# Softmax values and sums from one product per unit, normalized after a turn of square blocks

**Profiler page.** How to read it: one execution, slowest core, us unless ns; L and a number is a source line. 1 busy time by engine, 2 the same in 40 slices (tenths; PEclk the granted TensorE clock), 3 DMA queues, 4 the chain that set the end, 5 groups by cost and what they waited for, 6 DMA issues and landing times.

```text
span 53.6 us, 1518 instructions; the slowest of 8 cores (52.5 to 53.6 us)
## 1 busy us (share of the span) xinstructions
PE 47.5 (89%) x561; PEld 35.1 (65%) x561; DVE 36.5 (68%) x125; ACT 29.6 (55%) x70; POOL 25.9 (48%) x56
## 2 busy tenths in 40 slices
PE   4999999879999999999999999999999795997400
PEld 2338785657767686765989999999998562633000
DVE  3951679795996095762793878598967857966740
ACT  0760676267499379968799294417298314325300
POOL 5998199501988899918357210000580043263200
PEclk9999999999999999999999999999999999999999
DMA  0597999995100000000000000000000000000011
GB/s 0 165 265 149 248 293 347 342 348 186 43 15 0 0 0 12 0 6 0 12 0 0 0 0 6 0 12 0 0 6 0 0 0 0 0 0 0 0 49 49
DMA packets 1735, 3.42 MB, mean 64 GB/s; under 512 B 192, under 2 KB 1344, under 8 KB 1472
## 3 DMA queue, kind: packets, MB, share of 16 engines
q1 hardware_dynamic: 1440, 3.12, 20.6%
q10 hardware_dynamic: 288, 0.22, 1.3%
HBM read 3.20 MB, written 0.13 MB: 62 GB/s over the span
## 4 chain that ended last, share of the span: by engine, by line
PE 76%; DVE 11%; ACT 4%; issue 3%; POOL 1%; DVEq 0%; ACTq 0%
PE ps L1164 12%; PE ps L1100 9%; PE ps L1220 7%; PE ps L1032 4%; PE ps L1067 4%; PE ps L1035 4%; PE ps L1146 4%; PE ps L1147 3%; PE ps L1072 3%; PE ps L1148 3%; DVE acc L824 3%; PE ps L1229 2%; DVE x L861 1%; PE ps L1076 1%; PE ps L1109 1%
## 5 line engine op out<-in xcount | busy, mean ns | idle before, releaser
L379 POOL TENSOR_TENSOR rstd<-mv,half_neg 128x1 f32<-128x1 f32 (+1 forms) x7 | 4.1, 582 | 14.0 <-DVE mv L670 13.9
L1220 PE MATMUL ps<-const-float32-0.0 128*128 128x512 bf16 x26 | 8.4, 465 | 0.8 <-PEq L1302 0.8
L1164 PE MATMUL ps<-w_sb,h_sb 128*128 128x128 f32 x64 | 8.4, 279 | 0.0
L1164 PEld LDWEIGHTS ps<-w_sb,h_sb 128*128 128x128 f32 x64 | 7.6, 192 | 0.2 <-issue 0.2
L571 ACT ACTIVATE probs<-ps 128x512 f32<-128x512 f32 x10 | 5.6, 596 | 3.0 <-PE ps L1072 2.6
L752 DVE TENSOR_REDUCE neg_max<-ps 128x4 f16<-128x616 f32 x8 | 6.3, 803 | 0.8 <-PE ps L1035 0.6
L824 DVE SCALAR_TENSOR_TENSOR acc<-ps,wx,acc 128x128 f32<-128x128 f32 x14 | 4.9, 351 | 1.6 <-PE ps L1164 1.1
L596 ACT ACTIVATE h_sb<-ps 128x512 f32<-128x512 f32 x8 | 4.7, 592 | 2.2 <-PE ps L1148 2.1
L1146 PE MATMUL ps<-xn_hi,w_hi 128*128 128x128 f16 x32 | 5.7, 219 | 0.0
L1148 PE MATMUL ps<-xn_hi,w_lo 128*128 128x128 f16 x32 | 5.7, 219 | 0.0
L1147 PE MATMUL ps<-xn_lo,w_hi 128*128 128x128 f16 x32 | 5.7, 219 | 0.0
(11 more groups left out here) (207 smaller groups left out, 112.2 us busy)
## 6 DMA issues: line engine op xcount, KB each, us to landing
w_sb<-w SPq DMA_DIRECT2D x2, 1024.0 KB, 10.3
rest_sb<-w_rest SPq DMA_DIRECT2D x1, 263.5 KB, 6.1
ctxw_sb<-w_ctx SPq DMA_DIRECT2D x1, 193.0 KB, 4.9
mask_sb<-mask SPq DMA_DIRECT2D x1, 154.0 KB, 4.2
ctx_wk_sb<-ctx_wk ACTq DMA_DIRECT2D x1, 147.5 KB, 2.9
x_sb<-x SPq DMA_DIRECT2D x1, 128.0 KB, 2.6
out<-x SPq DMA_DIRECT2D x2, 64.0 KB, 1.6
wq<-w_q ACTq DMA_DIRECT2D x1, 64.0 KB, 4.4
```

The costliest lines, as they stand in the source:

```text
L1164: last = nc.tensor.matmul(down_place(s, e), h_sb[:, s, 2 * e + c, :], w2_sb[:, 2 * e + c, :], start=(c == 0), stop=(c == 1))
L1220: nc.tensor.matmul(bank(idle), zero.broadcast_to([P, P]), zero.broadcast_to([P, 4 * P]), start=True, stop=True)
```

**Timings so far.**

| | before |
|---|---|
| time, median of 3 | 55.87 us (55.75 to 55.93) |
| the profiled execution's own time | 55.42 us |
| its span | 53.6 us (cores 52.5 to 53.6) |
| TensorE busy | 47.5 us (89%) |
| VectorE busy | 36.5 us (68%) |
| ScalarE busy | 29.6 us (55%) |
| granted TensorE clock | 0.991 to 1.000 of full speed, by core |
| VectorE row maximum, 128x616 from PSUM | 803 ns each |
| VectorE reciprocal, 128x128 / 128x2 / 128x1 | 956 / 157 / 134 ns each |
| VectorE multiply, 128x128 (L775) | 290 ns each |
| TensorE share of the chain of waits | 76%; VectorE 11%, ScalarE 4% |

**Task.**

```python
def _L0_xattn_ref(query, key, value, mask, Wq, Wk, Wv, Wu, bu):
    B, S, D, H = (2, 256, 128, 16)
    DK = D // H
    scale = DK ** 0.25
    q = jnp.einsum('bsd,hdk->bhsk', query, Wq) / scale
    k = jnp.einsum('bsd,hdk->bhsk', key, Wk) / scale
    v = jnp.einsum('bsd,hdk->bhsk', value, Wv)
    scores = jnp.einsum('bhsk,bhtk->bhst', q, k)
    scores = jnp.where(mask[:, None, :, :] == 0, jnp.float32(-1000000000.0), scores)
    attn = jax.nn.softmax(scores, axis=-1)
    out = jnp.einsum('bhst,bhtk->bhsk', attn, v)
    out = jnp.transpose(out, (0, 2, 1, 3)).reshape(query.shape[0], query.shape[1], D)
    return out @ Wu + bu
...
    x = x + jnp.tanh(g_xattn[0]) * _L0_xattn_ref(_layernorm(x, axis=-1), ctx_1024, ctx_1024, mask_BxSxS2_ik1, L0_xattn_Wq, L0_xattn_Wk, L0_xattn_Wv, L0_xattn_Wu, L0_xattn_bu)
    x = x + jnp.tanh(g_ffn[0]) * _L0_ffn_ref(_layernorm(x, axis=-1), L0_ffn_Wg, L0_ffn_W1, L0_ffn_W2)
    x = x + jnp.tanh(g_xattn[1]) * _L1_xattn_ref(_layernorm(x, axis=-1), ctx_1024, L1_xattn_Wq, L1_xattn_bq, L1_xattn_Wk, L1_xattn_bk, L1_xattn_Wv, L1_xattn_bv, L1_xattn_Wr, L1_xattn_br)
    x = x + jnp.tanh(g_ffn[1]) * _L1_ffn_ref(_layernorm(x, axis=-1), L1_ffn_kernel, L1_ffn_input_scale, L1_ffn_kernel_scale, L1_ffn_bias)
    return x
```

**Modification.** One product now gives values and sums: each head's block of 32 weight columns holds its 8 value columns, a column of ones behind them, and zeros. A unit's 32 output rows per head are one head group's, so the four head groups get 128 columns each of the PSUM bank (512 in all, before 256); unit 4, which holds keys of all four groups, is multiplied once for each of them. VectorE turns the bank's 32x32 blocks (128x512), so that the sums stand in one column per block, takes 16 reciprocals per partition, scales, and turns the 128x128 result's blocks back. GpSimd clears a `vrest_col` of 512 columns instead of a `one_col` of 160.

```diff
@@ -23,7 +23,6 @@
 NG = H // HG
 ROWS = P // HG
 MROW = 3 * DK
-VB_G = P + DK
 E_N, F_N = 8, 256
 FC = E_N * F_N // P
 UF = 4
@@ -122,10 +121,8 @@
         k_lo = sb("k_lo", [P, T], F16)
         k_st = sb("k_st", [P, NG, T], F16)
         kdiag = sb("kdiag", [P, NG, HG, T], F16)
-        v_col = sb("v_col", [P, NG * VB_G], F32)
-        one_col = sb("one_col", [P, NG * (ROWS + DK)], F32)
-        vrest_col = sb("vrest_col", [P, HG, ROWS], F32)
-        onerest_col = sb("onerest_col", [P, ROWS], F32)
+        v_col = sb("v_col", [P, NG, HG, ROWS], F32)
+        vrest_col = sb("vrest_col", [P, NG, HG, ROWS], F32)
         kz = sb("kz", [P, T], F32)
         z_k = sb("z_k", [P, T], F32)
         z_arg = sb("z_arg", [P, T], F32)
@@ -161,7 +158,9 @@
         neg_max = sb("neg_max", [P, ST, NG, P], F16)
 
         probs = sb("probs", [P, ST, UNITS, HG * P], F32)
-        inv_sum = sb("inv_sum", [P, ST, P], F32)
+        av_t = sb("av_t", [P, ST, NG, P // ROWS, ROWS], F32)
+        inv_sum = sb("inv_sum", [P, ST, NG, P // ROWS], F32)
+        att_s = sb("att_s", [P, ST, P // ROWS, P // HG], F32)
         att_t = sb("att_t", [P, ST, P], F32)
         x1 = sb("x1", [P, ST, D], F32)
         xn_hi = sb("xn_hi", [P, ST, P], F16)
@@ -368,7 +361,7 @@
                                  ).then_inc(kdiag_zero, 1)
                 nc.gpsimd.memset(v_col[:], 0.0)
                 nc.gpsimd.memset(bias_rest[:], 0.0)
-                nc.gpsimd.memset(one_col[:], 0.0).then_inc(pool_zeros, 1)
+                nc.gpsimd.memset(vrest_col[:], 0.0).then_inc(pool_zeros, 1)
 
             def inverse_deviation(n, s):
 
@@ -390,9 +383,9 @@
             def sum_blocks(*_):
                 pool.wait_ge(ctx_in, 16)
                 pool.wait_ge(pool_zeros, 1)
-                nc.gpsimd.memset(one_col[:, :].rearrange("p (g r) -> p g r", g=NG)[:, :, 0:DK], 1.0)
-                nc.gpsimd.tensor_copy(onerest_col[:, :].rearrange("p (g k) -> p g k", k=DK),
-                                      cst("own_group").unsqueeze(2).broadcast_to([P, NG, DK])).then_inc(pool_zeros, 1)
+                nc.gpsimd.memset(v_col[:, :, :, DK], 1.0)
+                nc.gpsimd.tensor_copy(vrest_col[:, :, :, DK],
+                                      cst("own_group").unsqueeze(2).broadcast_to([P, NG, HG])).then_inc(pool_zeros, 1)
 
             def residual(*_):
 
@@ -497,7 +490,7 @@
             def values(*_):
                 act.wait_ge(v_mm, 1)
                 act.wait_ge(pool_zeros, 1)
-                nc.scalar.activation(in_blocks(v_col, P), ps[:, VB, 0:P].rearrange("p (g j k) -> p g j k", j=HG, k=DK),
+                nc.scalar.activation(v_col[:, :, :, 0:DK], ps[:, VB, 0:P].rearrange("p (g j k) -> p g j k", j=HG, k=DK),
                                      ACT.Copy).then_inc(v_ready, 1)
 
             def second_values(*_):
@@ -698,7 +691,8 @@
             def rest_values(*_):
 
                 dve.wait_ge(v_ready, 1)
-                nc.vector.tensor_tensor(vrest_col[:, :, :].rearrange("p j (g k) -> p g j k", k=DK),
+                dve.wait_ge(pool_zeros, 1)
+                nc.vector.tensor_tensor(vrest_col[:, :, :, 0:DK],
                                         ps[:, VB, P:2 * P].rearrange("p (g j k) -> p g j k", j=HG, k=DK),
                                         cst("own_group").unsqueeze(2).unsqueeze(3).broadcast_to([P, NG, HG, DK]),
                                         ALU.mult).then_inc(v_ready, 1)
@@ -770,10 +764,14 @@
 
             def normalize(s, _):
                 dve.wait_ge(av_mm[s], 1)
-                o = av_place(s)
-                settled(nc.vector.reciprocal(inv_sum[:, s, :], o[:, P:2 * P]))
-                nc.vector.tensor_tensor(att_t[:, s, :], o[:, 0:P], inv_sum[:, s, :], ALU.mult
-                                        ).then_inc(att_t_ready[s], 1)
+                settled(nc.vector.transpose(av_t[:, s, :, :, :].rearrange("p g b r -> p (g b r)"), av_place(s)))
+                settled(nc.vector.reciprocal(inv_sum[:, s, :, :], av_t[:, s, :, :, DK]))
+                settled(nc.vector.tensor_tensor(att_s[:, s, :, :].rearrange("p b (g k) -> p g b k", k=DK),
+                                                av_t[:, s, :, :, 0:DK],
+                                                inv_sum[:, s, :, :].unsqueeze(3).broadcast_to(
+                                                    [P, NG, P // ROWS, DK]), ALU.mult))
+                nc.vector.transpose(att_t[:, s, :], att_s[:, s, :, :].rearrange("p b c -> p (b c)")
+                                    ).then_inc(att_t_ready[s], 1)
 
             def project(s, _):
                 dve.wait_ge(y0_mm[s], 1)
@@ -1089,16 +1087,12 @@
                 if u == 0:
                     pe.wait_ge(pool_zeros, 2)
                 o = av_place(s)
-                for part in range(2):
+                for g in ((u,) if u < NG else range(NG)):
                     for j in range(HG):
                         r = slice(ROWS * j, ROWS * j + ROWS)
-                        at = P * u + ROWS * j
-                        if u < NG:
-                            v = v_col[:, at:at + ROWS] if part == 0 else one_col[:, ROWS * u:ROWS * u + ROWS]
-                        else:
-                            v = vrest_col[:, j, :] if part == 0 else onerest_col[:, :]
-                        last = nc.tensor.matmul(o[r, P * part:P * part + P], v, probs[:, s, u, P * j:P * j + P],
-                                                start=(u == 0 and part == 0), stop=(u == NG and part == 1),
+                        v = v_col[:, g, j, :] if u < NG else vrest_col[:, g, j, :]
+                        last = nc.tensor.matmul(o[r, P * g:P * g + P], v, probs[:, s, u, P * j:P * j + P],
+                                                start=(u == 0), stop=(u == NG and g == NG - 1),
                                                 skip_group_check=True)
                 if u == NG:
                     last.then_inc(av_mm[s], 1)

```

More of the change, by code:

```diff
@@ L245, in av_place @@
         def av_place(s):
-            return ps[:, AVB[s], 0:2 * P]
+            return ps[:, AVB[s], 0:NG * P]
         def down_place(s, e):
@@ L251, in down_place @@
             return ps[:, n, D * (e % 2):D * (e % 2) + D]
-        def in_blocks(t, rows):
-            return t[0:rows, :].rearrange("p (g r) -> p g r", r=VB_G)[:, :, 0:P].rearrange(
-                "p g (j c) -> p g j c", c=ROWS)[:, :, :, 0:DK]
         (x_in, mask_in, wq0_in, ctx_in, ctxw_in, rest_in, w1_in, w2_in, kern_in, wv0_in, stored) = sems(
```

**Effect.** Change in run time: +2.9%.

| | before | changed |
|---|---|---|
| time, median of 6 | 55.90 us (55.75 to 56.11) | 57.81 us (57.40 to 57.95) |
| ratio to before, 95% interval | | 1.0291 (1.0208 to 1.0374) |
| the same pair on another chip | 55.46 us | 57.01 us, ratio 1.0274 (1.0244 to 1.0304) |
| span of the profiled execution | 53.6 us | 55.9 us (cores 54.4 to 55.9) |
| TensorE busy | 47.5 us | 48.1 us |

The kernel became slower by some 1.6 us. The ratio leaves out executions in which the cores of one die ran at a lower clock; the medians of the table do not.

What follows compares the result with a forecast made beforehand. TensorE's fixed order, with steps waiting for ScalarE's exponentials and VectorE's normalization, was taken to bound the kernel, not its total work. Sum: 55.87 + 0.2 + 0.44 - 0.1 = 56.4 us, range 55.8 to 57.0.

Steps and rivals of the forecast that it cites:

- Where the savings go: TensorE, units 0 to 4: 0.9 us less work, but the first tile's 0.44 us gain is taken back by its last product.
- The other way that was named: Rival: TensorE's total work sets the end, 0.5 of the 0.9 us comes through, 55.4 us; chance of faster 0.16.
- The last product on the path: TensorE, each tile's last unit: starts only after ScalarE's exponentials; four products in place of two add 0.44 us.
- The VectorE chain: VectorE's normalization: turn 0.67, reciprocal 0.23, multiply 0.29, turn 0.27, gaps 0.12; about 1.58 us, 0.3 more than before.
- The slack of 0.1 us ahead of the first projection: TensorE ahead of the first projection: some 0.1 us of slack, so projection, norm and turn move by about 0.2 us.
- The second tile: Second tile: last exponentials 0.2 us later, last product adds 0.44; feed-forward starts about 0.65 us late.
- The 0.1 us that would be absorbed: From the feed-forward to 40.75 us TensorE runs without a gap; perhaps 0.1 us of the delay is absorbed.

**Why the prediction missed.**

Measured was a slowdown of 2.9% (55.87 to about 57.5 us; 2.7% on a second chip). The prediction had the direction and forecast 56.4 us with a range of 55.8 to 57.0; the time lies above it.

**The main cause of the outcome.** The change moved VectorE's multiply, which scales by the reciprocals, from an operand in PSUM to two operands in on-chip memory (SBUF), in two stretches where GpSimd subtracts weights for 1.16 us at a time. Once GpSimd's operation has begun, the multiply ends 0.15 us behind it, however early it was issued: 0.87 us in the first tile, 0.50 in the second, for 0.29. With those two GpSimd operations left out it took 0.29 in both, and the end came 0.8 us earlier. That is nearly half of the 1.7 us that the traces show. The rest: the four VectorE operations without any hold take 1.68 us for the 1.29 of the two before (0.5 us at the end, the difference between two kernels with the new products and no hold, one with four operations and one with two), and the doubled last product of the second tile 0.43. With the two GpSimd operations left out the kernel stood 0.85 us above before; added to 55.87 that makes an estimate of 56.7 us, inside the range. The hold is what carried the time out of it. With the four VectorE operations alone, the products as before, the multiply was held for 0.9 us in both tiles and the kernel was 1.76 us slower.

**Where the savings go (right).** It was said that TensorE saves 0.9 us but in the wrong place: each tile's last product waits for its exponentials, and in the first tile it takes back what the others gave. With the new products and the old normalization the first tile's normalization started 0.04 us later than before, counted from a TensorE step ahead of all the products, and the kernel was slower by about 0.5 us. The other way that was named, that TensorE's total work sets the end and the time falls to 55.4 us, did not come.

**The last product on the path (right, in the second tile).** Forecast 0.44 us, measured 0.43, from start of the product to start of the feed-forward (1.01 for 0.58).

**The VectorE chain (the step that failed).** It was put at 1.58 us, 0.3 more than before: turn 0.67, reciprocal 0.23, multiply 0.29, turn 0.27, gaps 0.12. Measured on the slowest core: 0.72, 0.25, 0.87, 0.31 and gaps, 2.25 us. Three of the four operations were sized within 0.05 us. (The 0.23 and 0.27 named no row; they were short by 0.02 and 0.04.) The multiply's 0.29 was taken from a row of before whose operand lay in PSUM, without a look at GpSimd. In the trace of before the same weight subtractions run over that multiply and don't touch it:

```profile
19.47 3.40 POOL L408 TENSOR_TENSOR w_lo<-w_s,w_hi 128x512 f16<-128x512 f32 x3
...
22.05 0.29 DVE L775 TENSOR_TENSOR att_t<-ps,inv_sum 128x128 f32<-128x128 f32 x1
```

That trace also held a sign of the danger. Two neighbouring VectorE operations of the same size have both operands in SBUF; the one beside a GpSimd operation took 0.38 us and ended 0.13 after it, the other, with GpSimd idle, took 0.29:

```profile
26.68 0.30 POOL L454 TENSOR_SCALAR over<-fo 128x128 bf16<-128x128 f32 x1
26.73 0.38 DVE L683 TENSOR_TENSOR fw<-fv,fc 128x128 f32<-128x128 f32 x1
27.14 0.29 DVE L684 TENSOR_TENSOR kern_r<-fw,fc 128x128 bf16<-128x128 f32 x1
```

No run took that GpSimd operation away, so this one is a reading and not a test. The range allowed for no such term.

The Trainium skill has the rule: in the page "SBUF — State Buffer", section "SBUF: two separate sides", the port pair that VectorE and GpSimd share is an exclusive lock, held for a whole instruction, and a VectorE operation with two SBUF inputs takes part in it when GpSimd's reads SBUF. The runs here agree: with half of the last product left out, two cores of one execution whose multiply started 0.02 us apart took 0.29 and 1.31 us, and in the first of them GpSimd's operation was 0.13 us longer. That the second SBUF operand is what exposes the multiply rests on this rule and on the multiply with a PSUM operand that ran untouched; the new multiply also reads with strides and a broadcast, which cost nothing with GpSimd quiet, and no run changed them beside a busy GpSimd.

**The slack of 0.1 us ahead of the first projection (wrong).** There was none: VectorE's chain grew by 0.97 us, and the projection came 0.98 later. Before and after, it starts 0.15 us behind VectorE's last operation.

**The second tile (missed).** The forecast charged only its last product. In fact TensorE also waited some 0.2 us ahead of the second projection, because the normalization there was long too: from start of feed-forward to second projection 2.16 us, for 1.93 before. With GpSimd quiet it was 1.95. Here there had been some slack: before, the second projection started 0.47 us after VectorE's last operation, against 0.15 for the first. The unheld chain used it up, and the hold went beyond it.

**The 0.1 us that would be absorbed (wrong).** Nothing was: a second projection 1.6 us later became an end 1.7 us later.

Summed from the traces, laid over each other at the first normalization: 0.98 to the first projection, less 0.03 up to the last product, 0.43 the last product, 0.23 the wait, and 0.1 in the rest, 1.7 us. On four cores of the profiled execution the granted clock fell to 0.81 in the feed-forward stage and added 0.3 to 0.7 us; on another chip the changed kernel had 1.00 there on every core and was still 2.7% slower.

**What to carry to other kernels.**

Before a VectorE operation's operand is moved from PSUM to SBUF, look at what GpSimd runs in that stretch: the price is not the operation's length but the rest of GpSimd's, so an earlier start can even cost more. Moving GpSimd's operation is a cure only if no VectorE operation of the same kind stands at its new place; here moving the subtraction out of the first tile's normalization gained 0.59 us up to the feed-forward and lost it again by the second projection (57.14 us, for 57.01 of the changed kernel on the same chip). And work saved ahead of a wait is worth nothing unless the step behind the wait, the one that grew, is counted separately.

**What the runs showed of the hardware.**

- VectorE held by GpSimd: beside a GpSimd subtraction of 1.16 us the multiply 128x128 with two SBUF operands took up to 1.32 us, and also a scaling 128x128 from bf16 to fp32, with one tensor operand, took 0.85 for 0.28 and ended 0.08 after GpSimd's operation. A turn of blocks of 128x128 (0.31), a reciprocal of 128x16 (0.25), both from SBUF, and operations with a PSUM operand (0.29) ran at their own length beside the same subtraction.
- The held multiply ended 0.14 to 0.15 us after GpSimd's recorded end, less than its own 0.29.
- Turning 32x32 blocks of fp32: 0.72 us for 128x512 from PSUM, 0.31 for 128x128 in SBUF. The Trainium skill, page "VectorE: DVE Perf Modes", section "The three transpose paths", has 311 ns for 128x128 in bf16; the fp32 one here took 311 to 313.
- VectorE's fp32 reciprocals: 956 ns for 128 per partition (from PSUM), 253 for 16, 134 to 136 for one.
